# Image 0's spectral filter beside image 1's gathers, and a blend of twelve three-operand operations

### What does this kernel compute?

```python
# per tap k: four corners of a bilinear sample, at positions that a convolution gives
v00 * (1 - wy) * (1 - wx) + v01 * (1 - wy) * wx + v10 * wy * (1 - wx) + v11 * wy * wx
y   = einsum('bckhw,ock->bohw', sampled * mask, reg_w)      # then group norm, relu, 1x1 fuse conv
x   = x + fused
# spectral filter on tokens t = layernorm(x): 16 filters, causal convolution by FFT of 8192
U   = irfft(rfft(phi)[:, k] * rfft(t))[:4096]
out = einsum('btkd,k,kde->bte', U_plus, sigma ** 0.25, Mpp) + (same for U_minus, Mpm)
x   = x + out + three-tap AR terms
```

### Which lines change?

1. Each tap's blend is twelve `scalar_tensor_tensor` operations on 128 x 128 (three corners, four tiles), each G times a per-partition weight plus `ps_a`. The weights are read from SBUF; their spread in PSUM is gone.
2. Image 0's half of the spectral filter (`convolve_bin`, `copy_v`, `mix_unit`, and the copies, turns and stores of its result) runs at taps 652 to 943, as 64 units of 4 frequencies by one of two halves, one pair of units in 9 taps. Its products are plain float32, not split; for that the mixed weights are also stored unsplit (`m32`). `stage_spectral` keeps image 1 alone, 16 iterations.
3. The mixing weights and the filters' transforms move from taps 760 to 890 to taps 226 to 330. Image 0's fuse, sum and token transforms are packed closer (one fuse step per tap instead of every second, a token chunk every 6 taps instead of 12), with PSUM banks of their own.

```diff
-NI = B * NF // FG
+NI = NF // FG
+HB = 4
+HS = 2 * HB
+UNITS = 2 * NF // HB
...
-        FS, SS, TT, TP, MM, MP, WK, KP, WM, WP = 500, 640, 660, 12, 760, 4, 793, 3, 822, 8
+        WS, WK, KP, WM, WP = 226, 238, 3, 266, 8
+        FS, SS, TT, TP, MM, MP = 500, 571, 580, 6, 630, 2
+        U_FIRST = 652
...
+        def unit_begin(u):
+            return U_FIRST + 9 * (u // 2) + 5 * (u % 2)
+
+        atoms = {}
+        for u in range(UNITS):
+            steps = (2, 2, 2, 1, 1) if u % 2 == 0 else (2, 2, 2, 2)
+            for i, count in enumerate(steps):
+                t = sum(steps[:i])
+                atoms[unit_begin(u) + i] = [(u, t + k) for k in range(count)]
...
+            def load_bin(u, j):
+                h, c = divmod(u, 2)
+                slot = (HB * u + j) % (2 * HB)
+                if u >= 2:
+                    sp.wait_ge(v_done, HS * (u - 2) + 2 * j + 2)
...
+                sp.dma_start(tt0[slot][:, :, :].bitcast(F32), src[f:f + 1, :, :, :, :]
+                             .rearrange("f s h r n -> (f s) h r n")).then_inc(tt_loaded[slot], 16)
...
+            def copy_v(u, t):
+                ci = HS * u + t
+                act.wait_ge(v_done, ci + 1)
...
+                nc.scalar.activation(V[u % 2][:, t, :, :], v_ps[ci % 2].rearrange("d (r k) -> d k r", k=KF), ACT.Copy)\
+                    .then_inc(v_copied, 1)
...
             def blend(n):
                 g, k = divmod(n, TAPS)
-                corner = lambda c: G[k % RING][:, :, c * C:(c + 1) * C]
-                three = G[k % RING][:, :, C:4 * C].rearrange("p j (c d) -> p j c d", c=3)
-                h = k % HALF_TAPS
                 dve.wait_ge(gathered[k % RING], (n // RING) * 64 + 64)
-                dve.wait_ge(weights_spread, n // HALF_TAPS + 1)
-                nc.vector.tensor_tensor(three, three, ps_w[:, :, h:h + 1].to_broadcast([128, 12, C])
-                                        .rearrange("p (j c) d -> p j c d", j=4), ALU.mult).then_inc(weighted, 1)
                 dve.wait_ge(first_corner, n + 1)
-                dve.wait_ge(weighted, n + 1)
-                nc.vector.tensor_tensor(ps_a[:, :, :], corner(1), ps_a[:, :, :], ALU.add).then_inc(added, 1)
-                if h == HALF_TAPS - 1 and n + 1 < NT:
-                    spread(n + 1)
-                dve.wait_ge(added, 2 * n + 1)
-                nc.vector.tensor_tensor(ps_a[:, :, :], corner(2), ps_a[:, :, :], ALU.add).then_inc(added, 1)
-                dve.wait_ge(turned, n + 1)
-                dve.wait_ge(added, 2 * n + 2)
-                nc.vector.tensor_tensor(acc[n % 3][:, :, :], corner(3), ps_a[:, :, :], ALU.add).then_inc(blended, 1)
+                if k == 0 and g == 0:
+                    dve.wait_ge(offsets_ready, 4)
+                elif k == 0:
+                    dve.wait_ge(om_loaded[g % 2], 32 * ((g + 1) // 2))
+                for c in range(1, 4):
+                    if c == 3:
+                        dve.wait_ge(turned, n + 1)
+                    for j in range(4):
+                        if c > 1:
+                            dve.wait_ge(added, 8 * n + 4 * (c - 2) + j + 1)
+                        out = acc[n % 3][:, j, :] if c == 3 else ps_a[:, j, :]
+                        ins = nc.vector.scalar_tensor_tensor(out, G[k % RING][:, j, c * C:(c + 1) * C],
+                                                             omw[g % 2][:, 3 * j + c - 1, k:k + 1], ps_a[:, j, :],
+                                                             ALU.mult, ALU.add)
+                        if c < 3:
+                            ins.then_inc(added, 1)
+                ins.then_inc(blended, 1)
...
+            def convolve_bin(u, t):
...
+                if ci >= 2:
+                    pe.wait_ge(v_copied, ci - 1)
+                nc.tensor.matmul(v_ps[ci % 2], ut0[us_][:, SRC[c][p], :], tt0[ts_][:, :, :].rearrange("p r n -> p (r n)"),
+                                 start=True, stop=True).then_inc(v_done, 1)
+
+            def mix_unit(u, k):
...
+                last = nc.tensor.matmul(y_ps[h % 2][:, 0:2 * C], m_first[:, c, k, :], V[u % 2][:, :, k, :],
+                                        start=(c == 0 and k == 0), stop=(c == 1 and k == KF - 1))
...
+                for u, t in atoms.get(n, []):
+                    if u + 1 < UNITS:
+                        convolve_bin(u + 1, t)
+                    mix_unit(u, 2 * t)
+                    mix_unit(u, 2 * t + 1)
...
-            with sp.Fori(0, B) as b:
-                with sp.Fori(0, NF // FG) as g:
-                    i = b * (NF // FG) + g
+            with sp.Fori(0, NI) as i:
```

More of the change, by code:

```diff
@@ L415, in stage_branches @@
         mt = flat(un).rearrange("c (s k e) -> c s k e", s=2, k=KM)
-        split = Carve(arena[:, 0:FU_AT])
+        WIN_END = 7 * (2 * RPAIRS + 1) * W
+        split = Carve(arena[:, WIN_END:UT_AT])
         mh, ml = ([split.take(2, KM, C).bitcast(F32R) for h in range(2)] for i in range(2))
+        m32 = [split.take(2, KM, C) for h in range(2)]
+        V = [arena[:, at:at + FU_AT].rearrange("c (n k r) -> c n k r", n=HS, k=KF) for at in (FU_AT, 0)]
+        m_first = arena[:, UT_AT:UT_AT + 2 * KF * C].rearrange("c (p k e) -> c p k e", p=2, k=KF)
+        SRC = ((0, 2), (1, 0))
+        QROW = 2 * 2 * S * KF
+        y2_tiles = y2_dram.rearrange("(i t f) p r s e -> i t (f p r s) e", t=4, f=2)
         side_ps = flat(ps_s[:, :, :])
         mw = side_ps.rearrange("c (k s e) -> c k s e", k=KM, s=2)
+        fuse_ps = [side_ps, ps_c[:, :]]
+        half_ps = [ps_c[:, :], ps_shared[:, :]]
+        region_ps = [ps_u, ps_s]
+        v_ps = [side_ps, ps_c[:, :]]
+        y_ps = [ps_shared[:, :], flat(ps_u[:, :, :])]
         f = Fusion(nc, sem, small, side_ps, 0, xpart, ystats, pw, fw, gp[:, :, :], gf[:, :], blk16[:, :], blk8[:, :],
@@ L471, in stage_branches @@
         mh_stored = pair("mh_stored")
+        m32_stored = pair("m32_stored")
+        u_loaded = [sem(f"first_u_loaded{j}") for j in range(2 * HB)]
+        tt_loaded = [sem(f"first_t_loaded{j}") for j in range(2 * HB)]
+        m32_loaded = sem("m32_loaded")
+        v_done = sem("v_done")
+        v_copied = sem("v_copied")
+        unit_mixed = sem("unit_mixed")
+        y_copied = sem("first_y_copied")
+        y_turned = sem("first_y_turned")
+        yt_copied = sem("first_yt_copied")
+        y2_stored = sem("first_y2_stored")
         ml_stored = pair("ml_stored")
         FIRST = GI * TAPS
-        FS, SS, TT, TP, MM, MP, WK, KP, WM, WP = 500, 640, 660, 12, 760, 4, 793, 3, 822, 8
+        WS, WK, KP, WM, WP = 226, 238, 3, 266, 8
+        FS, SS, TT, TP, MM, MP = 500, 571, 580, 6, 630, 2
+        U_FIRST = 652
         QS = S // 4
@@ L519, in stage_branches, with convolutions_at, bin_loads_at, half_done_at @@
         group_pairs = {gr: 1 + max(i for i, (m, p) in enumerate(pair_list) if m // 4 == gr) for gr in range(1, NG)}
+        def unit_begin(u):
[6 more added lines that the diff above has]
+                atoms[unit_begin(u) + i] = [(u, t + k) for k in range(count)]
+        def convolutions_at(n):
+            if U_FIRST - 4 <= n < U_FIRST:
+                return [(0, 2 * (n - U_FIRST + 4) + k) for k in range(2)]
+            return [(u + 1, t) for u, t in atoms.get(n, []) if u + 1 < UNITS]
+        def bin_loads_at(n):
+            if U_FIRST - 14 <= n < U_FIRST - 6:
+                return [divmod(n - U_FIRST + 14, HB)]
+            return [(u + 2, t // 2) for u, t in atoms.get(n, []) if t % 2 == 0 and u + 2 < UNITS]
+        def half_done_at(n, late):
+            for h in range(UNITS // 2):
+                if n == unit_begin(2 * h + 2) - 1 + late:
+                    return h
+            return None
         def chunk_at(n, late):
@@ L629, in store_m @@
                                  t[c % 2].rearrange("c s k e -> c s (k e)").bitcast(F32)).then_inc(done[c % 2], 16)
-            def side(n):
[L632 to L659, removed]
@@ new lines, in load_bin @@
+            def load_bin(u, j):
[3 more added lines that the diff above has]
+                    sp.wait_ge(v_done, HS * (u - 2) + 2 * j + 2)
+                f = HB * h + j
+                src = bass.AP(tensor=kern_dram.tensor, offset=c * (QROW // 2),
+                              ap=[[3 * 4 * QROW, NF], [KF, S], [2 * QROW, 6], [QROW, 2], [1, S * KF]])
+                sp.dma_start(tt0[slot][:, :, :].bitcast(F32), src[f:f + 1, :, :, :, :]
+                             .rearrange("f s h r n -> (f s) h r n")).then_inc(tt_loaded[slot], 16)
+                if c == 0:
+                    slot = (HB * h + j) % (2 * HB)
+                    for lo_, s0, n in ((0, 0, 1), (1, S, 2)):
+                        src = bass.AP(tensor=spec_dram.tensor, offset=s0 * C,
+                                      ap=[[3 * 2 * EX * C, B * NF], [C, S], [EX * C, 6], [1, n * C]])
+                        sp.dma_start(ut0[slot][:, lo_:lo_ + n, :].rearrange("p a d -> p (a d)").bitcast(F32),
```

(234 more changed lines are left out.)

110 lines of the change are left out of this document (50 added, 60 removed).

### What does the profiler show before the change?

How to read it: one execution, slowest core, us unless ns; L and a number is a source line. 1 busy time by engine, 2 the same in 40 slices (tenths; PEclk the granted TensorE clock), 3 DMA queues, 4 the chain that set the end, 5 groups by cost and what they waited for, 6 DMA issues and landing times. The chain is left out here.

```text
span 6188.5 us, 73176 instructions
## 1 busy us (share of the span) xinstructions
PE 4759.8 (77%) x19440; PEld 3080.7 (50%) x19440; DVE 4854.5 (78%) x6768; ACT 2687.2 (43%) x6474; POOL 3948.9 (64%) x4383
## 2 busy tenths in 40 slices
PE   7888888888888866666666666766566569999998
PEld 6666666666666632223232323332222237777777
DVE  5899999888888887877778888888887635666664
ACT  2444444444444333444444344333333344666663
POOL 4777777777777777777777777777777502222221
PEclk9999999999999987888888888898878779999999
DMA  6888888887878787888888888888887665555555
GB/s 210 255 268 251 269 256 268 250 259 244 259 244 260 239 256 241 265 273 273 270 267 252 264 269 268 266 280 297 280 254 236 211 233 149 148 149 149 149 149 179
DMA packets 642074, 1479.33 MB, mean 239 GB/s; under 512 B 104295, under 2 KB 258154, under 8 KB 640362
## 3 DMA queue, kind: packets, MB, share of 16 engines
q0 software_dynamic: 329056, 1050.72, 55.3%
q1 hardware_dynamic: 224250, 280.00, 14.1%
q10 hardware_dynamic: 88464, 145.06, 7.1%
HBM read 1364.27 MB, written 111.12 MB: 238 GB/s over the span
## 5 line engine op out<-in xcount | busy, mean ns | idle before, releaser
L743 POOL DMA_INDIRECT G<-table,om x3840 | 3663.4, 954 | 1192.3 <-issue 1156.6
L1305 PE MATMUL ps_y<-sT,RR 128*128 128x512 f32 x3840 | 2161.7, 693 | 39.7 <-issue 24.2
L1022 DVE TENSOR_TENSOR G<-G,ps_w 128x1536 f32<-128x1536 f32 x960 | 1680.5, 1751 | 396.0 <-DMA G<-table,om 369.5
L775 ACT ACTIVATE ps_a<-G,om 128x128 f32<-128x128 f32 x3840 | 1192.4, 357 | 1556.8 <-DMA G<-table,om 782.5
L1289 PE MATMUL ps_t<-ident,acc 128*128 128x128 f32 x3840 | 685.3, 306 | 1246.6 <-DVE acc L1033 1187.8
L1289 PEld LDWEIGHTS ps_t<-ident,acc 128*128 128x128 f32 x3840 | 465.0, 152 | 1785.3 <-DVE acc L1033 1708.0
L783 ACT ACTIVATE sT<-ps_t 128x512 f32<-128x512 f32 x960 | 571.6, 595 | 1258.9 <-PE ps_y L1305 1256.9
L1305 PEld LDWEIGHTS ps_y<-sT,RR 128*128 128x128 f32 x3840 | 772.0, 223 | 640.8 <-issue 640.7
L2086 DVE TENSOR_TENSOR vl<-ps_v,vh 128x512 fp32r<-128x512 f32 x1024 | 657.4, 686 | 334.9 <-ACT vh L2035 334.4
L1026 DVE TENSOR_TENSOR ps_a<-G,ps_a 128x512 f32<-128x512 f32 x960 | 668.5, 696 | 131.9 <-ACT ps_a L775 33.0
L2020 POOL DMA_DIRECT2D ut<-spec_dram x512 | 262.4, 513 | 785.6 <-PE ps_v L2102 638.6
(11 more groups left out here) (257 smaller groups left out, 2464.1 us busy)
## 6 DMA issues: line engine op xcount, KB each, us to landing
RR<-in_regw ACTq DMA_DIRECT2D x480, 256.0 KB, 4.2
tt<-kern_dram SPq DMA_DIRECT2D x512, 192.0 KB, 3.3
G<-table,om POOLq DMA_INDIRECT x3840, 4.0
y_dram<-yb SPq DMA_DIRECT2D x64, 512.0 KB, 5.7
ut<-spec_dram POOLq DMA_DIRECT2D x256, 96.0 KB, 3.4
arena<-y_dram SPq DMA_DIRECT2D x64, 256.0 KB, 4.8
yin<-y_dram SPq DMA_DIRECT2D x8, 2048.0 KB, 11.0
spec_dram<-arena SPq DMA_DIRECT2D x48, 256.0 KB, 4.8
```

The source lines that it names most:

```text
L743: pool.indirect_dma_start(G[k % RING][:, j, :], None, tables[g // GI], bass.IndirectOffsetOnAxis(ap=om[g % 2][:, j, 0, k:k + 1].bitcast(I3 ...
L775: last = nc.scalar.activation(ps_a[:, j, :], G[k % RING][:, j, 0:C], ACT.Copy, scale=om[g % 2][:, j, 1, k:k + 1])
L1022: nc.vector.tensor_tensor(three, three, ps_w[:, :, h:h + 1].to_broadcast([128, 12, C]) .rearrange("p (j c) d -> p j c d", j=4), ALU.mult). ...
L1305: last = nc.tensor.matmul(ps_y[:, half, :], taps[:, 128 * half:128 * half + 128], sT[n % 2][:, :], start=(k == t0), stop=(k == ends[br] - 1))
```

### How fast was the old version?

| what | value |
|---|---|
| time, median of 3 | 6189.15 us (6188.87 to 6189.15) |
| the profiled execution's own time | 6190.18 us |
| its span | 6188.5 us |
| PE / DVE / ACT / POOL busy | 77% / 78% / 43% / 64% |
| DMA moved | 1479.33 MB, mean 239 GB/s |
| taps (gathers) | to about 4950 us |
| image 1's fuse and transforms | about 4950 to 5130 us |
| spectral stage | about 5130 to 6120 us |
| output | the last 68 us |

### Faster or slower?

The edit saved 7.8% of the run time.

| | before | after |
|---|---|---|
| time, median | 6189.01 us (6187.25 to 6189.15, 4 runs) | 5706.06 us (5705.9 to 5709.75, 4 runs) |
| ratio to before | | 0.9222, 95% interval 0.9211 to 0.9234 |
| span of the profiled execution | 6188.5 us | 5708.0 us |
| PE / DVE / ACT / POOL busy | 77% / 78% / 43% / 64% | 82% / 69% / 47% / 67% |

The kernel is 483 us faster. Of the page after, the busy slices of GpSimd, the granted TensorE clock and DMA show the shape: GpSimd keeps one pace over the slices 2 to 34 (now of 143 us), and the slices 24 to 33, where the filter runs, have a clock and a DMA share of 0.9 or more.

What follows compares the result with a forecast made beforehand. GpSimd's gathers were taken to bound the kernel up to 4950 us, with the spectral stage serial at the end. 6189 - 490 (sixteen iterations) + 20 (stretched taps) = 5720 us, 8 times in 10 between 5685 and 5860.

Steps and rivals of the forecast that it cites:

- The pace: Taps up to 4950 us: GpSimd's four gathers set 5.02 us per tap, so a quicker blend gains nothing by itself.
- The part on the path: Spectral stage, serial at the end, 990 us for two images: removing 16 of 32 iterations saves 490 us.
- some 5 us of filling: Spectral stage: deducted from the 495 us that half the stage takes, leaving 490 us saved.
- The twelve operations: New blend on VectorE: operations overlap, 263 ns apart, 3.25 us per tap; loop with corner and handovers 4.64 us.
- two handovers: Loop of corner and blend in series: some 0.15 us for both together, per tap.
- The forecast way to be slower: Blend's twelve operations don't overlap: loop 5.61 us, 960 taps lose 0.59 us each, kernel 6265 us; slower given 0.05.
- TensorE: Filter's taps: TensorE gets about what the offset convolutions cost it early on, 4.3 us per tap.
- 20 us for stretched taps: Taps: allowance of 20 us added to the forecast time for taps that stretch.
- the tightest resource in the filter's taps: DMA over 290 taps: half the spectral stage's traffic adds 0.18 to a share of 0.81.

### Why was the prediction right, and where a term was off?

The main cause of the measured outcome: the change takes sixteen iterations of some 30.7 us off a stage in which nothing else runs, and puts the work under taps whose pace GpSimd sets anyway, with four gathers of 0.954 us and 0.30 us of issue each. That stage's copies span 490.1 us instead of 980.7 us, 490.6 us saved; the kernel as a whole gained 483 us. Putting the sixteen iterations back at the end, with all else of the change kept, gave 6202.69 us, 12 us above the kernel before.

- **The pace.** The prediction took it from the gathers: 0.954 us and 0.30 us of issue each, 5.02 us per tap, and concluded that a quicker blend gains nothing. Right: the gathers last 954 ns after, too, and the new blend alone in the kernel before took 6194.97 us against 6190.7 us, ratio 1.0007 (0.9997 to 1.0016), although it took 593 us off VectorE. One reading under this step was loose: GpSimd's share was called the same in two stretches, but their rows read 0.755 and 0.725. The second stretch runs to 4950 us, 34 us past the last gather; without these it is 0.76, so the step stands.
- **The part on the path.** 490 us forecast, 490.6 us measured. The forecast halved a stretch of 990 us and took off some 5 us of filling, for which it named no row. The copies show it afterwards: they span 980.7 of the 990 us, and half of the rest is 4.7 us.
- **The twelve operations.** They were forecast to overlap, 263 ns apart, 3.25 us per tap; measured 259 ns and 3.19 us. With the corner's 1.24 us in front and two handovers of 0.10 and 0.09 us (0.15 us forecast for both, from no row) the loop takes 4.62 us, 4.64 forecast, under the pace of 5.03 us. The forecast way to be slower, twelve operations without overlap, did not come. The pair of 256-column operations in the old trace, 0.39 to 0.40 us apart, was enough to size this, but the step from 396 ns at 256 columns to 263 ns at 128 stands in no row: from the lengths there, 479 and 352 ns, it would have been 396 - 127 = 269 ns, and 3.31 us.
- **TensorE.** Forecast at 4.3 us per tap in the filter's taps, measured 4.38 us; it held nothing up. The forecast took this from a stretch with a granted clock of 0.94 and did not say that the clock would rise so far in the filter's taps. It did: 0.97 there, 0.82 with the filter left out.
- **The term that was off: 20 us for stretched taps.** The spectral stage starts 11.1 us later, not 20, and the reason given was wrong. The prediction called DMA the tightest resource in the filter's taps, 0.81 + 0.18 of its time, and the share did become 1.00. But with the filter left out of the taps, DMA back at 0.81, the kernel took 5711.57 us, a ratio of 0.9227 to the kernel before against 0.9222 with it: the full DMA queues cost nothing that can be measured. The delay is made earlier. The last gather starts 8.9 us later than before, and 6.9 us of that arise within 34 taps from 1593 us on, where the mixing weights' work now stands: from 1600 to 1800 us the gathers lose 6.9 us to waits for blends, before the change none. What adds the 2.2 us behind the last gather was not tried; they are no larger than the spread of the executions (5705.9 to 5709.75 us). So the allowance met a delay of another cause, and that the two are of one order is luck.
- **What the prediction did not see.** It judged the blend by VectorE's time alone. Its form matters through GpSimd: with the blend put back to one multiply and three adds, and the multiply's weights in SBUF because the filter uses their PSUM bank, the changed kernel took 6706.79 us, 1000.7 us more, and the gathers' mean rose from 954 to 1219 ns. The three-operand form reads one tensor and a per-partition weight from SBUF and leaves the gathers at 954 ns, as the multiply with weights in PSUM did, and it frees the bank. By itself it gains nothing, but the filter uses what it frees.

### What carries over to other kernels?

Find the engine whose busy time and issue gaps add up to the pace of a stage; work of the other engines can be hidden there up to that pace, and the gain is what it no longer costs where it was alone. Before shortening an operation ask whether anything waits for it: 593 us of VectorE were saved here for no change in time. Where GpSimd issues the DMAs that set the pace, look at where the operands of VectorE's tensor operations lie, not only at how long they take.

### What did the runs show of the hardware that was not expected?

- A VectorE multiply with both tensors in SBUF held up GpSimd's indirect gathers: with the old blend put into the changed kernel, one that began inside the multiply took 1.90 us instead of 0.95 us, and in the kernel before, with this operand alone moved from PSUM to SBUF, 969 of 3840 gathers, one per tap, became longer, the mean went from 954 to 1225 ns and the time from 6187.55 to 7233.23 us. The multiply itself was no slower (1759 against 1751 ns). The same section of the Trainium skill says that a probe had shown `tensor_tensor` not "stalling DMA"; with the indirect gathers of this kernel the multiply did stall them, and the measurement decides. What inside the engine holds the gather is not shown by a run.
- A DMA busy share of 1.00 at 298 GB/s did not slow the gathers' issue: 636 gathers in 800 us with the filter, 637 without it at 0.81 and 250 GB/s. The full share was no bound here.
- TensorE's granted clock rose with its load. In the taps from 3300 to 4100 us it was 0.97 of 2.4 GHz with the filter's matmuls (695.91 us busy) and 0.82, so partly at the 1.2 GHz level, without them (520.14 us busy). From 3300 to 4750 us the mean of the contraction's matmul was 618 ns with the filter and 787 ns without, 569.6 us busy against 748.5 us for the same 1154 matmuls, so part of the room for the filter's work came from the clock.
